# A recommendation tower with pair interactions: another opening order, kernel blocks loaded pair by pair, single transposes in the first quarter, 16 gather cells

**Profiler page.** The page is one execution under the profiler, slowest core; times in us unless marked ns, Lnnn a source line. Parts: engine busy times, 40 slices in busy tenths (PEclk is TensorE's granted clock), DMA queues, the critical chain, the costliest instruction groups (busy, mean ns, idle before and its releaser), DMA issues.

```text
span 466.2 us, 7691 instructions
## 1 busy us (share of the span) xinstructions
PE 431.8 (93%) x3296; PEld 222.8 (48%) x3296; DVE 302.7 (65%) x284; ACT 33.9 (7%) x53; POOL 241.9 (52%) x260
## 2 busy tenths in 40 slices
PE   0878997799999999999989999999999999989996
PEld 0545665467667677676533333333333333324442
DVE  0046767288878787888658788878798787860000
ACT  1120000000010000000100000000100000000222
POOL 5777777777447777777777777777400000000000
PEclk9999999799999999999989999999999999989999
DMA  7433344245434444445313232322211100000000
GB/s 258 122 70 101 101 110 120 49 111 127 119 91 119 118 118 118 116 120 125 90 48 96 69 75 71 74 71 74 63 45 47 45 1 0 1 0 0 1 0 0
DMA packets 24051, 35.94 MB, mean 77 GB/s; under 512 B 6321, under 2 KB 7089, under 8 KB 24018
## 3 DMA queue, kind: packets, MB, share of 16 engines
q1 hardware_dynamic: 15826, 27.05, 19.9%
q0 software_dynamic: 8192, 8.40, 9.4%
HBM read 35.43 MB, written 0.00 MB: 76 GB/s over the span
## 4 chain that ended last, share of the span: by engine, by line
PE 79%; POOL 12%; issue 5%; DMA 2%; DVE 2%; ACT 1%; ACTq 0%; DVEq 0%
PE banks L550 44%; PE row_sums L514 23%; POOL gathered L335 12%; PE banks L570 5%; PE banks L578 3%; PE banks L493 3%; DMA gathered<-in_tbl,ids_sb 2%; PE row_sums L570 1%; DVE products L431 1%; DVE products L437 1%; DMA ids_sb<-in_ids 0%; DVE products L439 0%; ACT fields L374 0%; ACT fields L385 0%; PE banks L585 0%
## 5 line engine op out<-in xcount | busy, mean ns | idle before, releaser
L335 POOL DMA_INDIRECT gathered<-in_tbl,ids_sb x256 | 241.7, 944 | 90.5 <-issue 74.7
L550 PE MATMUL banks<-fields,kernels 64*128 64x256 f32 (+1 forms) x1536 | 243.4, 460 | 1.9 <-DVE products L431 1.1
L550 PEld LDWEIGHTS banks<-fields,kernels 64*128 64x128 f32 x1536 | 140.7, 187 | 103.1 <-DVE products L425 41.8
L431 DVE TENSOR_TENSOR products<-banks,fields 128x1024 f32<-128x1024 f32 x116 | 134.6, 1216 | 52.7 <-PE banks L550 52.7
L425 DVE TENSOR_TENSOR products<-banks,fields 128x1024 f32<-128x1024 f32 (+1 forms) x128 | 144.3, 1184 | 33.5 <-PE banks L550 33.4
L514 PE MATMUL row_sums<-products,selector 128*32 128x256 f32 (+1 forms) x1488 | 122.5, 462 | 2.1 <-DVE products L439 2.1
L514 PEld LDWEIGHTS row_sums<-products,selector 128*32 128x32 f32 x1488 | 42.4, 111 | 67.5 <-issue 33.2
L493 PE MATMUL banks<-identity_sb,gathered 128*128 128x128 f32 x128 | 20.2, 287 | 25.8 <-DMA gathered<-in_tbl,ids_sb 24.7
L350 ACT ACTIVATE fields<-banks 128x1024 f32<-128x1024 f32 (+1 forms) x25 | 17.7, 717 | 252.0 <-PE banks L493 252.0
L493 PEld LDWEIGHTS banks<-identity_sb,gathered 128*128 128x128 f32 x128 | 13.8, 142 | 37.4 <-issue 14.6
L570 PE MATMUL banks<-sums,w_head 128*128 128x512 f32 x48 | 22.3, 614 | 0.0
(11 more groups left out here) (19 smaller groups left out, 23.1 us busy)
## 6 DMA issues: line engine op xcount, KB each, us to landing
kernels<-in_kernel_stream SPq DMA_DIRECT2D x96, 256.0 KB, 2.7
gathered<-in_tbl,ids_sb POOLq DMA_INDIRECT x256
fields<-in_w_top SPq DMA_DIRECT2D x1, 512.0 KB, 3.7
fields<-in_w_rows SPq DMA_DIRECT2D x1, 512.0 KB, 4.6
w_top_sb<-in_w_top SPq DMA_DIRECT2D x1, 512.0 KB
ids_sb<-in_ids SPq DMA_DIRECT2D x1, 128.0 KB, 2.2
identity_sb<-in_identity SPq DMA_DIRECT2D x1, 64.0 KB, 4.3
sums<-in_dense_t SPq DMA_DIRECT2D x4, 16.0 KB
```

What stands on the lines that cost most here:

```text
L335: nc.gpsimd.indirect_dma_start(gathered[:, slot, t, EMB * odd:EMB * (odd + 1)], None, tables[field], bass.IndirectOffsetOnAxis(ap=ids_sb[: ...
L431: nc.vector.tensor_tensor(made.rearrange("p (u c) w -> p u c w", c=2), inner[:, :, :, :], second.to_broadcast([P, 2, 2, width]), ALU.mult) ...
L550: last = matmul(bank_pair(FILL_OF_STEP[k])[:, chunk, width * i:width * (i + 1)], kernels[rows, load % KERNEL_SLOTS, at:at + P], fields[row ...
```

**Timings so far.**

| | before |
|---|---|
| median of three runs | 469.27 us |
| the profiled execution's own time | 468.04 us |
| its span | 466.2 us |
| TensorE busy | 431.8 us (93%) |
| VectorE busy | 302.7 us (65%) |
| GpSimd busy | 241.9 us (52%) |
| ScalarE busy | 33.9 us (7%) |
| granted TensorE clock, mean | 0.983 |

**Computes.**

```python
e = jnp.stack([tbl_f[ids[:, f]] for f in range(32)], axis=1)       # 1024 x 32 x 64
rows, cols = np.triu_indices(32, k=1)
p, q = e[:, rows, :], e[:, cols, :]
pij = jnp.einsum('bpe,dpe,bpd->bp', p, kernel, q)                  # 1024 x 496
z = pij @ W.T + b
h = jnp.concatenate([z, dense_ctx], axis=1)
h = jnp.maximum(h @ W_top1 + b_top1, 0.0)
h = jnp.maximum(h @ W_top2 + b_top2, 0.0)
y = h @ W_top3
```

**Change tried.**

- **Opening order.** TensorE makes the head weights first, then takes the first pair, then makes the head bias. The fills are numbered accordingly, and the head weights' inputs are loaded right behind the ids.
- **Kernel blocks.** Only the first of the eight slots is loaded at once; each of the next seven waits until one more pair has been gathered. The dense inputs and the later layers' weights are loaded behind kernel load 16.
- **Takes.** All 16 pairs of the first quarter are taken singly.
- **Gather cells.** `gathered` has 16 cells of two tiles instead of 8 slots of four. A pair of the first two pieces holds one cell, a pair of the last piece two, and a gather waits for the takes of the pairs that held its cells before.

```diff
-GATHER_SLOTS = 8
+GATHER_CELLS = 16
...
-EARLY_PAIRS = 12
...
-        _count = 1 if _piece == 0 and _at < EARLY_PAIRS else BANK_COLS // _width
+        _count = 1 if _piece == 0 else BANK_COLS // _width
...
+GATHER_COLS = 2 * P
+GATHER_CELL, GATHER_BEFORE, GATHERED_TILES = [], [], []
+_next, _holder, _tiles = 0, [None] * GATHER_CELLS, [0] * GATHER_CELLS
+for _n, (_piece, _m) in enumerate(GATHERS):
+    _count = PIECES[_piece][1] // GATHER_COLS
+    GATHER_CELL.append(_next)
+    GATHER_BEFORE.append([_holder[c] for c in range(_next, _next + _count) if _holder[c] is not None])
+    _tiles[_next] += 2 * (PIECES[_piece][1] // P)
+    GATHERED_TILES.append(_tiles[_next])
+    for _c in range(_next, _next + _count):
+        _holder[_c] = _n
+    _next = (_next + _count) % GATHER_CELLS
...
-FILLS = [("take", 0), ("weights", 0), ("weights", 1)]
-FILL_OF_STEP, FILL_OF_TAKE = [], {0: 0}
+FILLS = [("weights", 0), ("weights", 1), ("take", 0)]
+FILL_OF_STEP, FILL_OF_TAKE = [], {0: 2}
...
-        gathered = sb("gathered", [P, GATHER_SLOTS, HALF // P, P])
+        gathered = sb("gathered", [P, GATHER_CELLS * GATHER_COLS // P, P])
...
             sp.dma_start(ids_sb[:, :], ids).then_inc(ids_loaded, 16)
+            load_head_input(w_top1, w_top1_sb)
+            load_head_input(w_rows, w_rows_sb)
             sp.dma_start(b_rec_sb[:, :], b_rec).then_inc(head_inputs_loaded, 16)
             sp.dma_start(b_top1_sb[:, :], b_top1).then_inc(head_inputs_loaded, 16)
-            load_head_input(w_top1, w_top1_sb)
-            load_head_input(w_rows, w_rows_sb)
             sp.dma_start(identity_sb[:, :], identity).then_inc(identity_loaded, 16)
-            for load in range(KERNEL_SLOTS):
+            load_kernels(0)
+            for load in range(1, KERNEL_SLOTS):
+                sp.wait_ge(pair_gathered[GATHER_CELL[load - 1]], 16 * GATHERED_TILES[load - 1])
                 load_kernels(load)
...
                 load_kernels(load)
+                if load == 2 * KERNEL_SLOTS:
+                    load_head_rows()
...
-                slot = n % GATHER_SLOTS
-                if n >= GATHER_SLOTS:
-                    pool.wait_ge(filled, FILL_OF_TAKE[TAKE_OF_PAIR[GATHERS[n - GATHER_SLOTS]]] + 1)
                 first, width = PIECES[piece]
+                cell = GATHER_CELL[n]
+                if GATHER_BEFORE[n]:
+                    pool.wait_ge(filled, max(FILL_OF_TAKE[TAKE_OF_PAIR[GATHERS[old]]] for old in GATHER_BEFORE[n]) + 1)
...
+            copy_weights(0, 0)
+            copy_weights(1, 1)
             copy_take(0)
-            copy_weights(0, 1)
-            copy_weights(1, 2)
...
+            pe.wait_ge(head_inputs_loaded, 16 * 4)
+            make_head_weights(0, 0)
+            make_head_weights(1, 1)
             pe.wait_ge(identity_loaded, 16)
             take(0)
             make_head_bias()
-            make_head_weights(0, 1)
-            make_head_weights(1, 2)
```

More of the change, by code:

```diff
@@ L221, in dlrm_tower @@
         kernel_loaded = [sem(f"kernel_loaded{i}") for i in range(KERNEL_SLOTS)]
-        pair_gathered = [sem(f"pair_gathered{i}") for i in range(GATHER_SLOTS)]
+        pair_gathered = [sem(f"pair_gathered{i}") for i in range(GATHER_CELLS)]
         filled = sem("filled")
@@ L285, in load_head_input, with load_head_rows @@
                              ).then_inc(head_inputs_loaded, 16)
+            def load_head_rows():
+                sp.wait_ge(sums_zeroed, 1)
+                for s in range(4):
+                    row = 32 * s + 2 * LAST_POSITIONS
+                    sp.dma_start(sums[row:row + DENSE_ROWS, ROW_TILES - 1, :],
+                                 dense_t[DENSE_ROWS * s:DENSE_ROWS * (s + 1), :]).then_inc(dense_loaded, 16)
+                sp.dma_start(b_top2_sb[:, :], b_top2).then_inc(weights_loaded, 16)
+                sp.dma_start(w_top3_sb[:, :], w_top3).then_inc(weights_loaded, 16)
+                sp.dma_start(w_top2_sb[:, :, :], w_top2.rearrange("(t p) c -> p t c", p=P)
+                             ).then_inc(weights_loaded, 16)
+                sp.wait_ge(head_weights_ready, 2)
+                for s in range(4):
+                    row = 32 * s + 2 * LAST_POSITIONS
+                    sp.dma_start(w_head[row:row + DENSE_ROWS, ROW_TILES - 1, :],
+                                 w_top1[Z_DIM + DENSE_ROWS * s:Z_DIM + DENSE_ROWS * (s + 1), :]
+                                 ).then_inc(weights_loaded, 16)
@@ L335, in _ @@
                         nc.gpsimd.indirect_dma_start(
-                            gathered[:, slot, t, EMB * odd:EMB * (odd + 1)], None, tables[field],
+                            gathered[:, GATHER_COLS // P * cell + t, EMB * odd:EMB * (odd + 1)], None, tables[field],
                             bass.IndirectOffsetOnAxis(ap=ids_sb[:, column:column + 1], axis=0),
-                        ).then_inc(pair_gathered[slot], 16)
+                        ).then_inc(pair_gathered[cell], 16)
         @block.scalar
@@ L463, in make_head_bias @@
             def make_head_bias():
-                pe.wait_ge(head_inputs_loaded, 16 * 4)
                 for t in range(H1_TILES):
@@ L486, in take @@
                     n = GATHERS.index((piece, m))
-                    slot = n % GATHER_SLOTS
-                    rows = sum(PIECES[p][1] for p, _ in GATHERS[slot:n + 1:GATHER_SLOTS])
-                    pe.wait_ge(pair_gathered[slot], 16 * 2 * (rows // P))
+                    cell = GATHER_CELL[n]
+                    pe.wait_ge(pair_gathered[cell], 16 * GATHERED_TILES[n])
                     for t in range(width // P):
                         at = (m - pairs[0]) * width + P * t
-                        last = nc.tensor.transpose(flat_bank_pair(fill)[:, at:at + P], gathered[:, slot, t, :],
-                                                   identity_sb[:, :])
+                        last = nc.tensor.transpose(flat_bank_pair(fill)[:, at:at + P],
+                                                   gathered[:, GATHER_COLS // P * cell + t, :], identity_sb[:, :])
                 last.then_inc(filled, 1)
```

**Effect.** The edit saved 1.6% of the run time.

The changed kernel took 460.58 us (median of 4 runs, 459.57 to 461.95); the kernel before, measured beside it, 469.24 us. The ratio is 0.9835, with a 95% interval of 0.9803 to 0.9867 (the quotient of the two medians is 0.9815): 8.7 us less, where 5.7 us less was forecast. The profiled execution took 459.57 us, with a span of 457.8 us.

The account below looks back on a forecast made before the run. In the first quarter, gathers (a pair about every 5 us) and TensorE were taken to set the pace in turns. Saving 7.3 us, less 1.2 and 0.6, gave 5.5 us less, 463.8 us; likeliest 463.5, range 459.5 to 467 us.

Parts of the forecast that it names:

- Single takes: End of first quarter: 5.6 us of waits and 1.7 us of slow reduction behind them go, 7.3 us saved.
- What three more takes cost: First quarter: a wait for the product of about 0.4 us, three more times, 1.2 us lost.
- The 16 cells: Gathers after the first quarter: counted as nothing, since no later gather is waited for in the trace.
- The opening: Start: head weights fill 13.08 us of idle TensorE, but the eighth pair comes no earlier; counted as nothing.
- The burst of kernel blocks: First quarter: blocks 7 to 12, freed when the seventh pair lands, run beside the eighth's gathers; 0.6 us lost.
- The way to the other side: TensorE idles in pieces from 20 to 45 us, drops to low rate, arrives late: about 472 us; slower given 0.05.

**Why the prediction was right, and where its sum was wrong.**

The kernel became faster by 8.7 us (469.24 to 460.58 us, ratio 0.9835, 0.9803 to 0.9867); 463.5 us was forecast with a range of 459.5 to 467 us, and 463.8 us by the sum of its terms. The main cause is that TensorE no longer waits for gathers at two places, the end of the first quarter (5.6 us) and the start of the last piece (1.8 us), and no longer runs at its low rate (granted clock 0.50, 1.2 GHz) behind them. The first is removed by the single takes, the second by the 16 gather cells. Put alone on the kernel before, single takes gave 463.97 us and the cells 463.38 us, beside 467.79 us for the kernel before on that chip: each 0.95% faster by the ratios. Both together without the new opening gave 459.24 us, beside 469.15 us.

- **Single takes: right.** The forecast was that the take of four pairs would no longer stand 5.6 us for its last two pairs and that the reduction behind it would run at full rate, 7.3 us in all. Between the take of the eighth pair and the first copy of finished sums behind that place 8.01 us went; 1.1 us of them are the transposes of three pairs (0.37 us each), which only moved to a later place, so 6.9 us are gained.
- **What three more takes cost: a little too small.** They were put at 1.2 us of waits for VectorE's products. From that copy of sums to the first take of the second piece 2.60 us were given back: the 1.1 us of moved transposes and 1.5 us of cost. The waits in it are 0.43 and 0.16 us, less than forecast; another 0.6 us stand in the 24 multiplications right behind two of these takes (8 in 1.07 us and 16 in 2.29 us, where 32 take 3.66 us elsewhere), and the rest is not assigned. Net 5.4 us, where 6.1 us was forecast.
- **The 16 cells: this step failed.** They were counted as nothing, because "no later gather is waited for in the trace". That was untrue: the profile of the kernel before has a wait of 1.82 us for gathers at 234.36 us, with 16 instructions behind it at the low rate that took 5.13 us instead of 3.75 us. The cells saved 3.84 us there. The range did not need them: without them the rows give 4.56 us, about 464.7 us, which lies in it too. The chain runs over 100 us: with eight slots GpSimd stood 10.32 us at 123 us until TensorE took the first pairs of the second piece, and at 1.25 us a gather that delay reached the third piece. With eight pairs in store put back into the changed kernel, GpSimd paused 6.45 us, TensorE waited 1.80 and 2.27 us in the third piece, and the kernel took 464.3 us (461.6 to 466.1 us). With 16 cells GpSimd did not stop there, and no take of the third piece waited for gathers.
- **The opening: right that it brings nothing.** The head weights moved into the 13 us of idle time at the start, and the kernel did not end earlier for it, because the gathers, at about 5 us a pair, fix when the eighth pair comes (44.99 us before, 45.84 us after). With the old opening put back, and single takes and cells kept, the kernel took 459.24 us against 460.58 us. The intervals of the two ratios overlap (0.9749 to 0.982 and 0.9803 to 0.9867), so whether the new opening costs a little or nothing is not shown; it gains nothing that these runs show. In the two profiles the low rate stands at different places: with the old opening behind a wait of 2.53 us for the eighth pair (about 1.6 us lost), with the new one in the last layers (1.65 us lost).
- **The burst of kernel blocks: not settled.** 0.6 us was put down for the eighth pair's gathers running beside blocks 7 to 12. The take came 0.85 us later, and the burst is there: six blocks were issued between 39 and 47 us, two in the kernel before, and the pair's last gather, begun at 42.0 us in both, landed after 3.72 us instead of 2.81 us. With all blocks loaded at once and the weights still first the take came at 45.12 us, but with the whole old opening put back, and only two blocks issued there, it came at 45.76 us, that gather landing after 3.62 us; kernels with one opening differ by 1.0 us among themselves.
- **The way to the other side: its condition came true, its price did not.** TensorE did fall to the low rate in the thin opening, where it stands idle in pieces; it was feared to arrive late with all that follows, for 472 us. The granted clock was 0.66 between 20 and 30 us, and 16 instructions at 25.12 us took 3.78 us against 2.00 us before. It cost nothing at the eighth pair, since TensorE still waited 1.32 us for that pair afterwards.

The sum by rows is 0.85 - 8.01 + 2.60 - 3.84 = -8.40 us of span, the measured 466.2 to 457.8 us. The forecast of -5.5 us fell short by the cells' 3.84 us; its other terms came to -4.56 us, 0.9 us less than forecast.

The low rate adds to what a removed wait is worth: 1.7 us to the 5.6 us at the first place, about 2 us to the 1.8 us at the second. On such stretches the Trainium skill (TensorE: Matmul & The Clock Gate, section on the HAM oscillation in real kernels) says that a wait for a DMA between stretches of matmuls can let the engine begin the next one at half its clock. This case's trace agrees at that take: 32 instructions of a reduction took 3.64 us at a granted clock of 0.50 behind its waits, against 1.93 us at 1.00 for the same 32 some 19 us earlier. The low rate does not follow every such wait, as the last section shows.

**What to carry to other kernels.**

A buffer that is too shallow can cost its wait far from where the producer stood: look for pauses of the producer (here 10.32 us of GpSimd at 123 us) and then follow its queue to the end of the program for the place where the consumer comes up against it. Before counting a deeper buffer as worth nothing, read the consumer's waits for that producer over the whole span, not only around the edit. And work moved into idle time before a stage that is paced by something else does not shorten anything; two waits on one paced producer are not independent either, since what one stops losing the next can lose (5.64 us ahead became 3.6 us with single takes alone).

**What the runs showed of the hardware.**

- Waits of nearly the same length were followed by the low rate in one execution and not in another. Behind 1.82 us before the sixth pair of the third piece 16 instructions took 5.13 us, at a granted clock of 0.50 at their start (before); behind 1.80 us at the same place with eight pairs in store they took 3.75 us, at 1.00. Behind the 2.13 us wait for VectorE before the last sums, which every one of these kernels has, the low rate came in six of the eight profiles, those of the kernel before and the changed one among them, and stayed away with the last four pairs taken together again and with the old opening put back; that alone is 1.65 us, and comparisons of less than about 0.4% between these kernels do not tell a cause without the trace.
- The landing of one pair's gathers, with the same opening, differed by 1.0 us between the profiles of four kernels (take of the eighth pair at 44.74 to 45.76 us), though GpSimd began the pair's last gather at about 42 us in each. The later two have 16 cells, the earlier two eight pairs in store; whether that or chance parts them is not shown.
